# First expert layer: results stored in slot order by SyncE and gathered by position in the combine

### What is the reference?

```python
xf = x.reshape(-1, d)                      # 4096 x 128, normalised
logits = xf @ router_w.T                   # 8 experts
topv, topi = jax.lax.top_k(logits, k)      # k = 2
topw = jax.nn.softmax(topv)
idx_flat, w_flat = topi.reshape(-1), topw.reshape(-1)
sort_idx = jnp.argsort(idx_flat)           # 8192 entries, stable
rev = jnp.repeat(jnp.arange(n), k)[sort_idx]
chunks = xf[rev].reshape(e, n * k // e, d) # eight equal chunks of the sorted list
h = gelu(einsum('ecd,edf->ecf', chunks, w1))     # 128 -> 512
y = einsum('ecf,efd->ecd', h, w2).reshape(n * k, d)
out = zeros((n, d)).at[rev].add(y * w_flat[sort_idx][:, None])
```

### What was edited?

In the first expert layer alone, SyncE stores each group of results with one linear DMA, in the order of the slots. The positions of the entries, which VectorE has already computed, are kept as integers in `slot_i`. After the loop GpSimd fetches, for each of 8 groups of tokens, 8 tiles of rows by position with indirect DMAs into `yb`; its addition of the share of group g-2 comes behind the fetches of group g. SyncE passes on each group once its fetches have landed. The second expert layer keeps its scatters and linear loads.

```diff
+        slot_i = sb("slot_i", [P, TOPK * TILES], I32)
...
+        GATHERED = 16 * SGT * (SGROUPS // 4)
...
+                yrows = y_dram[n].rearrange("(t p) d -> p t d", p=P)
+                landed = 16 if r == 1 else 16 * SGT
+
                 def turn(i, load):
                     for k in range(4):
-
-                        sp.wait_ge(y_out[r][k], i * (16 * SGT) + 16 * SGT)
+                        if r == 1:
+                            sp.wait_ge(ys_ready[r], i * 4 + (k + 1))
+                            sp.dma_start(yrows[:, bass.ds((i * 4 + k) * SGT, SGT), :], ys[:, k]).then_inc(y_out[r][k], 16)
+
+                        sp.wait_ge(y_out[r][k], i * landed + landed)
                         sp.sem_inc(ys_free[r], 1)
...
+                if r == 1:
+                    for g in range(GROUPS):
+                        sp.wait_ge(g_in[r][g % 4], GATHERED + 16 * TOPK * GT * (g // 4 + 1))
+                        sp.sem_inc(yb_ready[r], 1)
+                    return
...
-                        hold(ys_ready[r], G + 1)
-                        scatter(k)
+                        if r == 3:
+                            hold(ys_ready[r], G + 1)
+                            scatter(k)
...
                 for k in range(4):
-                    pool.wait_ge(y_out[r][k], 16 * SGT * turns)
+                    pool.wait_ge(y_out[r][k], (16 if r == 1 else 16 * SGT) * turns)
+                if r == 1:
+                    pool.wait_ge(y_ready[r], SGROUPS)
+
+                    def fetch(g):
+                        for j in range(GT):
+                            for k in range(TOPK):
+                                col = k * TILES + g * GT + j
+                                pool.indirect_dma_start(yb[:, g, j, k * D:(k + 1) * D], None, y_dram[n],
+                                                        bass.IndirectOffsetOnAxis(ap=slot_i[:, col:col + 1], axis=0))\
+                                    .then_inc(g_in[r][g % 4], 16)
+
+                    for g in range(GROUPS):
+                        if g >= 4:
+                            pool.wait_ge(g_in[r][g % 4], GATHERED + 16 * TOPK * GT)
+                        fetch(g)
+                        if g >= 2:
+                            add_share(g - 2, g % 2)
+                    for g in range(GROUPS - 2, GROUPS):
+                        add_share(g, g % 2)
+                    return
...
+                ch.did(dve.tensor_copy(slot_i[:], pos_i[:, 0]))
```

More of the change, by code:

```diff
@@ L451, in ffn @@
                 for c, (g0, g1) in enumerate(YB_CUTS):
-                    sp.wait_ge(yb_in[c], 16 * (n + 1))
+                    sp.wait_ge(yb_in[c], 16)
                     sp.sem_inc(yb_ready[r], g1 - g0)
@@ L574, in scatter, with add_share @@
                                                 ys[:, k, j, :], None).then_inc(y_out[r][k], 16)
+                def add_share(g, u):
+                    xs_g = x[:, bass.ds(g * GT, GT), :]
+                    hold(share_ready[r], g + 1)
+                    pool.tensor_tensor(xs_g, xs_g, upd[:, u], ALU.add).then_inc(share_added[r], 1)
                 pool.wait_ge(xn_out[r], 16 * GROUPS)
@@ L598, in ffn @@
                 for k in range(4):
-                    pool.wait_ge(y_out[r][k], 16 * SGT * turns)
+                    pool.wait_ge(y_out[r][k], (16 if r == 1 else 16 * SGT) * turns)
[17 more added lines that the diff above has]
+                    return
                 with pool.Fori(0, GROUPS // 2) as i:
                     for u in range(2):
[L603 to L606, removed]
+                        add_share(i * 2 + u, u)
             ffn(1)
```

### What does the profiler show before the change?

How to read it: one execution, slowest core, us unless ns; L and a number is a source line. 1 busy time by engine, 2 the same in 40 slices (tenths; PEclk the granted TensorE clock), 3 DMA queues, 4 the chain that set the end, 5 groups by cost and what they waited for, 6 DMA issues and landing times.

```text
span 946.5 us, 18689 instructions
## 1 busy us (share of the span) xinstructions
PE 618.2 (65%) x5346; PEld 438.0 (46%) x5346; DVE 519.3 (55%) x1392; ACT 447.3 (47%) x1075; POOL 577.6 (61%) x554
## 2 busy tenths in 40 slices
PE   0940523977777405763899999999962397777740
PEld 0320422654554302442677777777752265455430
DVE  4537784111111067994899999999868511111106
ACT  0615312434333141434889999999832243433414
POOL 6156026677777461555877777777702667777744
PEclk9975665999999856886999999999985599999985
DMA  6000220123222250344311111111020012322217
GB/s 179 0 1 0 67 67 20 43 74 95 75 72 76 78 180 1 67 118 122 91 80 80 79 79 79 79 79 79 40 66 23 20 45 74 96 72 75 73 63 239
DMA packets 74912, 69.65 MB, mean 74 GB/s; under 512 B 31872, under 2 KB 62592, under 8 KB 74880
## 3 DMA queue, kind: packets, MB, share of 16 engines
q1 hardware_dynamic: 66688, 52.47, 17.8%
q0 software_dynamic: 8192, 16.79, 6.1%
HBM read 48.26 MB, written 20.97 MB: 73 GB/s over the span
## 4 chain that ended last, share of the span: by engine, by line
PE 27%; DMA 19%; DVE 13%; issue 13%; SPq 12%; POOL 11%; DVEq 2%; ACT 2%; POOLq 1%; ACTq 1%
DMA sb_kb<-qk_dram 11%; PE bank L1283 10%; DMA sb_results<-xn_dram,sb_tcol 6%; POOL sb_results L567 6%; SPq L473 5%; POOL y_dram L573 3%; SPq L463 2%; PE bank L1349 2%; PE ps_s L1326 2%; PE ps_s L1262 2%; DVE sb_results L1034 2%; PE ps_s L1166 2%; DVE sb_hot_hi L997 2%; DVE sb_xn L860 2%; PE ps_s L1275 2%
## 5 line engine op out<-in xcount | busy, mean ns | idle before, releaser
L647 POOL TENSOR_TENSOR sb_results<-sb_results,sb_c_causal_t 128x512 f32<-128x512 f32 x128 | 162.5, 1271 | 51.1 <-ACT sb_results L779 49.2
L573 POOL DMA_INDIRECT y_dram<-sb_results,sb_ecol x128 | 125.1, 978 | 56.7 <-issue 37.2
L726 ACT ACTIVATE sb_results<-ps_s 128x512 f32<-128x512 f32 x96 | 57.3, 597 | 206.0 <-PE ps_s L1275 206.0
L785 ACT ACTIVATE sb_results<-ps_s,sb_nm 128x128 f32<-128x128 f32 x512 | 145.9, 369 | 12.8 <-DVE sb_nm L1107 12.8
L567 POOL DMA_INDIRECT sb_results<-xn_dram,sb_tcol x128 | 122.7, 959 | 45.0 <-issue 31.7
L1283 PE MATMUL bank<-sb_w2b,sb_results 128*128 128x128 f32 x1024 | 120.1, 275 | 0.0
L1029 DVE COPY sb_xs<-ps_s 128x512 f32<-128x512 f32 x32 | 22.1, 692 | 175.4 <-PE ps_s L1262 175.4
L1283 PEld LDWEIGHTS bank<-sb_w2b,sb_results 128*128 128x128 f32 x1024 | 117.2, 192 | 1.4 <-issue 1.0
L1103 DVE COPY_PREDICATED ps_s<-sb_causal,ps_s 128x256 f32<-128x256 int32 x256 | 97.5, 425 | 30.2 <-PE ps_s L1326 29.2
L1107 DVE TENSOR_REDUCE sb_nm<-ps_s 128x2 f32<-128x256 f32 x256 | 95.9, 416 | 0.0
L1166 PE MATMUL ps_s<-sb_c_ident,sb_xn 128*128 128x128 f32 x128 | 25.2, 334 | 105.9 <-DVE sb_xn L860 105.8
(11 more groups left out here) (161 smaller groups left out, 1149.4 us busy)
## 6 DMA issues: line engine op xcount, KB each, us to landing
sb_h<-qk_dram SPq DMA_DIRECT2D x32, 288.0 KB
sb_kb<-qk_dram SPq DMA_DIRECT2D x96, 96.0 KB
sb_results<-y_dram SPq DMA_DIRECT2D x6, 1024.0 KB, 10.6
qk_dram<-sb_results SPq DMA_DIRECT2D x32, 192.0 KB, 3.4
xn_dram<-sb_h SPq DMA_DIRECT2D x16, 256.0 KB, 2.2
sb_w1b<-in_w SPq DMA_DIRECT2D x16, 256.0 KB, 2.9
sb_w2b<-in_w SPq DMA_DIRECT2D x16, 256.0 KB, 3.4
sb_results<-xn_dram,sb_tcol POOLq DMA_INDIRECT x128, 2.5
```

What stands on the lines that cost most here:

```text
L573: pool.indirect_dma_start(y_dram[n], bass.IndirectOffsetOnAxis(ap=ecol[:, k, j:j + 1], axis=0), ys[:, k, j, :], None).then_inc(y_out[r][k] ...
L647: pool.tensor_tensor(pTc[:, s % LANES].rearrange("p (k q) -> p k q", q=P), pT[:, s % LANES].rearrange("p (k q) -> p k q", q=P), C["causal_ ...
L785: ins = act.activation(pb[:, s0 % LANES, k, :], ps_s[s0 % 2][:, 2 * k * P:(2 * k + 1) * P], ACT.Exp, bias=nm[:, s0 % 2, k:k + 1])
```

### How fast was the old version?

| | |
|---|---|
| time, median of 3 runs | 949.62 us (949.09 to 950.2) |
| span of the profiled execution | 946.5 us |
| PE busy | 618.2 us (65%) |
| DVE busy | 519.3 us (55%) |
| ACT busy | 447.3 us (47%) |
| POOL busy | 577.6 us (61%) |
| indirect DMAs, `y_dram<-sb_results` (L573) | 128, 125.1 us of POOL |
| indirect DMAs, `sb_results<-xn_dram` (L567) | 128, 122.7 us of POOL |

### What was predicted before the run?

GpSimd's indirect DMAs bound the old loop, TensorE the new one; 64 uncovered fetches follow it. About 60 us lost against 31 gained gave 28 us more: 978 us predicted, range 970 to 988 us.

### What happened to the run time?

The kernel now needs 2.6% more time.

The changed kernel takes 975.51 us (median of 4 runs, 971.11 to 976.53) against 949.36 us before (4 runs): a ratio of 1.0265, 95% interval 1.0249 to 1.0281. It is slower by 26 us. The spans of the two profiled executions, 946.5 and 974.4 us, are 27.9 us apart, and the trace of the kernel after says where they lie.

The account below looks back on a forecast made before the run.

Parts of the forecast that it names:

- GpSimd set the loop's pace: First expert layer's old loop: 8 indirect DMAs a group make about 10 us on GpSimd, against under 8 us of TensorE work.
- The new pace of the loop: First expert layer without scatters: TensorE sets 7.7 us a group; last product ends about 31 us earlier, near 289 us.
- The store of the last group: Loop's end: copying and storing the last group takes some 3.5 us, so fetches begin near 292.5 us.
- The fetches: Behind the loop: 64 x 1.27 us is 81 us, plus five GpSimd additions of about 1.55 us; last issued near 381 us.
- The tail: After the last gather's issue: landing, share, addition, combine and statistics of the last group add some 7.5 us.
- What follows: Everything after the combine's last statistics is shifted as it is; the second expert layer is untouched.
- Combine's end: End of the last statistics behind the first expert loop: near 389 us, against 360.5 us before.
- The way to the other side: Rival on fetches: without scatters each takes under 0.8 us, 64 take 51 us, time about 948 us; chance of faster 0.03.

### Why was the prediction right?

**The main cause.** The slowdown comes from 64 indirect DMAs of GpSimd. In the expert loop, as scatters, they overlapped TensorE's work; as fetches behind the loop, nothing covers them. With these fetches added to the old loop, scatters kept, the kernel took 1017.07 us (one run), 68.2 us more than before. With the new loop and the old linear loads behind it, which bring rows in slot order and not each token's own, it took 908.86 us, 40.0 us less. 68.2 less 40.0 is 28.2 us; the whole change measured 26.2 us (975.51 against 949.36, ratio 1.0265).

**GpSimd set the loop's pace.** The prediction had 8 indirect DMAs a group at 0.98 us of work and 0.3 us of issue as the limit, over TensorE's work of less than 8 us. In the old loop the second product started every 10.2 us, which is 8 times 1.27 us. With the scatters gone, TensorE's busy time in a stretch of 100 us went from 75 to 100 us and its granted clock stayed at 1.00. This held.

**The new pace of the loop.** The prediction had 7.7 us a group and the last product's end near 289 us; it was 7.45 us, and 285.9 us. The term was a little large because it added whole durations of two of TensorE's operations. The trace overlaps them: from the start of one operation to the start of the next, transposes, second product and first product take 0.43, 3.58 and 3.43 us. So the gain was 34.8 us up to there, and not 31.

**The store of the last group.** 3.5 us were predicted from the last product to the first fetch; it took 4.0 us.

**The fetches.** The prediction had 64 at 1.27 us, 81 us, and 7.8 us for five additions between them. A fetch took 1.25 us from start to start, an addition pushed the next fetch back by 1.15 us and not 1.55, as it fills the gap of 0.3 us that is there anyway, and the last fetch began 85.0 us after the first, where the prediction had some 88.5. With half of the fetches left out the next stage began 40.3 us earlier, 1.26 us for each one left out: nothing else paces this stage. Nor does it matter that the rows lie scattered: rows at a regular distance took 84.9 us.

**The tail.** For what follows the last fetch the prediction had some 7.5 us; it was 10.2 us from its start to the end of the last statistics. Three of GpSimd's additions still stood behind the fetches, and VectorE had the combines of three groups and the statistics of four to do one after the other.

**What follows.** The prediction shifted the rest as it is. It grew by 3.3 us in the profiled execution: 1.3 us are the hold-up of VectorE by GpSimd's fill, which goes away when the fill is moved, and 2.0 us in the remaining 584 us are not explained. Traces of variants of this kernel differ by 4 us there; the two shortest, 582.1 and 582.2 us, are the two without fetches, so a part of the fetches in it is neither shown nor ruled out.

Combine's end was thus predicted 4 us too late (389 against 385.0 us) and the rest 3.3 us too short. The two errors cancel nearly. Inside the first, a late last product (3 us) and too long a term for the fetches (3.5 us) were partly made up by too short a tail (2.7 us). Part of the closeness of 978 to 975.5 us is luck of this kind.

**The way to the other side.** The strongest doubt was that a fetch might take under 0.8 us once the loop's transfers were gone. It did not: with little else running, GpSimd still needed 0.95 us and a gap of 0.30 us. With fetches of 128 instead of 512 bytes a row, the time was 975.64 us and a fetch 0.951 us, though the busy share of the DMA engines fell from 0.21 to 0.11. So GpSimd's time for the instruction sets the pace, and the bytes moved don't.

### What carries over to other kernels?

Taking work off the engine that paces a loop is worth only the distance to the next limit: here 10.2 us a group fell to 7.45 us, though GpSimd's own load fell by half. Before indirect DMAs are moved, count them and look at what covers them in the new place; 64 of them behind a loop were 80 us here, with 128 bytes a row as with 512. A layout that spares a scatter and needs a gather instead moves the cost of an indirect DMA and does not remove it.

### What did the runs show of the hardware?

An indirect DMA that reads 128 rows cost GpSimd 0.95 to 0.96 us and 0.30 us to the next, in or out of a busy loop, with rows at a regular distance or scattered, with 128 or 512 bytes a row. The scatters of the old loop took 0.98 us, hardly more.

A fill by GpSimd, which reads nothing, held VectorE up: a small operation with one input that began at 385.65 us took 1.62 us instead of 0.18 and ended with the fill; the two behind it in the queue ended with it. Three operations with two inputs just before it ran beside the same fill at 0.21 us each, and the statistics, which have one input, took 0.86 us for four tiles beside it, as in the kernel before: not every operation is held. The same three small operations ended with the fill in the other traces where the two met: at 388.07 us with fetches of 128 bytes a row, at 426.58 with the fetches behind the old loop and at 347.00 with half of the fetches, each within 0.04 us of the end of the fill. The Trainium skill, "SBUF — State Buffer", section "SBUF: two separate sides", has VectorE and GpSimd share one pair of ports as an exclusive lock for a whole instruction, taken by operations of VectorE in a two-port mode, and by those with two inputs only against an operation of GpSimd that reads. The operations with two inputs agree with that. The held one agrees if it ran in a two-port mode, which the trace doesn't show; that the port is the reason was not tested here beyond moving the fill away, after which it took 0.18 us.
